# Key loop of a cross-attention kernel: one fp32 transpose of z, then the split; squares to normalised keys in whole tiles of 1024; G's lower half in fp32

**Profile.** One profiled execution on the slowest core, in us unless ns is written; L12 is line 12 of the kernel. 1 busy time (PEld: TensorE's weight loads), 2 busy tenths in 40 slices (PEclk: granted clock), 3 DMA queues, 4 the chain that ended last, 5 costly groups with the idle time before them and its releaser, 6 DMA issues.

```text
span 200.7 us, 3302 instructions
## 1 busy us (share of the span) xinstructions
PE 192.7 (96%) x818; PEld 129.3 (64%) x818; DVE 166.5 (83%) x469; ACT 142.6 (71%) x363; POOL 97.4 (49%) x138
## 2 busy tenths in 40 slices
PE   7499999999999999999999999999999999999984
PEld 2265556767667676676766767667665677775533
DVE  2799999999898998989989899898888996422571
ACT  2587878888897888978889788897896765403000
POOL 3105708986484664846648466484764443010020
PEclk9999999999999999999999999999999999999999
DMA  5969200101001010010100101000000000000000
GB/s 178 375 202 292 60 5 3 49 0 54 0 12 47 0 52 0 9 44 0 52 0 11 42 0 52 0 0 0 0 0 0 0 3 0 0 0 0 3 2 7
DMA packets 5882, 7.78 MB, mean 39 GB/s; under 512 B 488, under 2 KB 3432, under 8 KB 5872
## 3 DMA queue, kind: packets, MB, share of 16 engines
q1 hardware_dynamic: 5216, 5.74, 9.9%
q10 hardware_dynamic: 512, 1.08, 1.5%
q0 software_dynamic: 144, 0.85, 1.1%
HBM read 7.64 MB, written 0.03 MB: 38 GB/s over the span
## 4 chain that ended last, share of the span: by engine, by line
PE 92%; DVE 3%; DMA 2%; issue 0%; SPq 0%; POOL 0%; POOLq 0%; ACT 0%
PE ps L947 21%; PE ps L936 12%; PE ps L937 11%; PE ps L938 11%; PE ps L953 5%; PE ps L955 5%; PE ps L952 5%; PE ps L964 4%; PE ps L919 4%; PE ps L958 3%; DMA ctx_s<-in_ctx 2%; PE ps L987 1%; PE ps L1069 1%; PE ps L1086 1%; PE ps L1076 1%; PE ps L998 1%
## 5 line engine op out<-in xcount | busy, mean ns | idle before, releaser
L378 POOL TENSOR_TENSOR kn_lo<-kn,kn_hi 128x512 fp32r<-128x512 f32 x43 | 55.5, 1290 | 45.7 <-ACT kn_hi L500 45.7
L678 DVE TENSOR_REDUCE n<-k_sq 128x8 f32<-128x512 f32 x98 | 63.1, 678 | 10.3 <-ACT k_sq L517 10.0
L694 DVE SCALAR_TENSOR_TENSOR kn<-rinv,ps 128x512 f32<-128x512 f32 x98 | 66.8, 681 | 0.9
L517 ACT ACTIVATE k_sq<-ps 128x512 f32<-128x512 f32 x98 | 56.9, 596 | 10.8 <-PE ps L938 7.5
L947 PE MATMUL ps<-kn,z 128*128 128x512 f32 x98 | 50.1, 593 | 0.0
L936 PE MATMUL ps<-wk_lo,zT_hi 128*128 128x512 f32 x98 | 42.3, 431 | 0.0
L937 PE MATMUL ps<-wk_hi,zT_lo 128*128 128x512 f32 x98 | 38.8, 396 | 0.0
L938 PE MATMUL ps<-wk_hi,zT_hi 128*128 128x512 f32 x98 | 38.7, 395 | 0.0
L952 PE MATMUL ps<-kn_hi,z_lo 128*128 128x512 f32 x43 | 34.2, 796 | 0.0
L500 ACT ACTIVATE kn_hi<-kn 128x512 fp32r<-128x512 f32 x43 | 26.8, 623 | 0.0
L522 ACT ACTIVATE nrm<-n 128x8 f32<-128x8 f32 x98 | 19.8, 202 | 8.7 <-DVE n L678 8.0
(11 more groups left out here) (162 smaller groups left out, 198.3 us busy)
## 6 DMA issues: line engine op xcount, KB each, us to landing
ctx_s<-in_ctx SPq DMA_DIRECT2D x12, 256.0 KB, 2.7
row<-in_rows POOLq DMA_DIRECT2D x1, 832.0 KB, 7.3
wk_s<-in_wk ACTq DMA_DIRECT2D x2, 256.0 KB, 3.5
wq_s<-in_wq ACTq DMA_DIRECT2D x1, 512.0 KB, 6.6
w_s<-in_w SPq DMA_DIRECT2D x2, 256.0 KB, 6.4
fc_q<-in_fc SPq DMA_DIRECT2D x2, 256.0 KB, 7.9
wv_s<-in_wv SPq DMA_DIRECT2D x1, 512.0 KB, 5.0
wo_s<-in_wo SPq DMA_DIRECT2D x1, 512.0 KB
```

The lines of the kernel that those rows point to most:

```text
L378: nc.gpsimd.tensor_tensor(kn_lo[:, buf, :], kn[:, buf, HALF:INNER], kn_hi[:, buf, :].bitcast(F32), ALU.subtract).then_inc(kn_lo_ready, 1)
L517: nc.scalar.activation(k_sq[:, buf, half * HALF:(half + 1) * HALF], k_ps[buf][:, half, :], ACT.Square).then_inc(sq_ready, 1)
L678: nc.vector.tensor_reduce(n2[:, buf, half * HH:(half + 1) * HH], heads(k_sq[:, sq, :])[:, half * HH:(half + 1) * HH, :], AX_X, ALU.add).th ...
L694: nc.vector.scalar_tensor_tensor(heads(kn[:, buf, :])[:, h, :], rinv[:, buf, h].unsqueeze(2).broadcast_to([P, HH, XD]), 1.0 / TINY, k_ps[k ...
```

**Old kernel.**

- time, median of 3 runs: 203.18 us (201.98 to 203.43)
- the profiled execution's span: 200.7 us
- PE busy: 192.7 us, 96%
- DVE busy: 166.5 us, 83%
- ACT busy: 142.6 us, 71%
- POOL busy: 97.4 us, 49%
- chain that ended last: PE 92%, DVE 3%, DMA 2%
- DVE busy in 80 to 100 us: 19.28 of 20.00 us
- ACT busy in 80 to 100 us: 17.36 of 20.00 us
- granted TensorE clock in every 20 us stretch: 1.00

**Computes.**

```python
# x [1, 64, 128]: queries; ctx [1, 6272, 128]: the context, key and value rows alike
Kn = layernorm(ctx, ln1_g, ln1_b)                 # 6272 x 128
k  = split_heads(Kn @ wk)                         # 16 heads of 64: 1024 columns
v  = split_heads(Kn @ wv)
qn = q / max(norm(q), 1e-12);  kn = k / max(norm(k), 1e-12)      # per row and head
attn = einsum('bhqd,bhkd->bhqk', qn, kn)          # no softmax
out  = einsum('bhqk,bhkd->bhqd', attn, v)
x = x + (Q + out @ wo + bo, then layernorm, gelu MLP, residual)
x = x + small attention over the 64 rows;  x = x + small gated MLP
```

**Patch.**

- z is no longer split before the transpose. Four fp32 transposes per group give z transposed in one PSUM bank; ScalarE copies it to zT_hi (fp32r) and VectorE subtracts to get zT_lo. Before, ScalarE copied both.
- The split of z for G is one GpSimd pair of 128x512 per group (before: parts on GpSimd and on ScalarE).
- The head sums, the root, the reciprocal and the normalisation are one instruction each per tile, for all 16 heads (before: two each, for 8 heads). The squares stay two.
- The layer norm's shift (ln_mr, ln_c) is computed on VectorE, one tile after the variance; before, on GpSimd.
- G's lower half is one fp32 product on every tile, as before. The last product of the upper half (with kn_lo) is issued one tile later.

```diff
+        def split_from(j, last):
+            return HALF
...
-            def head_sums(s, sq, buf, half):
-                dve.wait_ge(sq_ready, s * 2 + (1 + half))
-                nc.vector.tensor_reduce(n2[:, buf, half * HH:(half + 1) * HH],
-                                        heads(k_sq[:, sq, :])[:, half * HH:(half + 1) * HH, :], AX_X,
-                                        ALU.add).then_inc(n2_ready, 1)
...
+            def head_sums(s, sq, buf):
+                dve.wait_ge(sq_ready, s * 2 + 2)
+                nc.vector.tensor_reduce(n2[:, buf, :], heads(k_sq[:, sq, :]), AX_X, ALU.add).then_inc(n2_ready, 1)
+            def inverse(s, buf):
+                dve.wait_ge(nrm_ready, s + 1)
+                nc.vector.reciprocal(rinv[:, buf, :], nrm[:, buf, :]).then_inc(rinv_ready, 1)
+            def normalise(s, kbuf, buf):
+                dve.wait_ge(rinv_ready, s + 1)
...
                     dve.wait_ge(g_added, s - KN + 1)
                 nc.vector.scalar_tensor_tensor(
+                    heads(kn[:, buf, :]), rinv[:, buf, :].unsqueeze(2).broadcast_to([P, XH, XD]), 1.0 / TINY,
+                    k_ps[kbuf].rearrange("p a (h d) -> p (a h) d", d=XD), ALU.min, ALU.mult).then_inc(kn_ready, 1)
```

The loop body of VectorE:

```diff
-                    if place == 0 and prepare:
-                        rstd(slot, GROUP, group)
-                    head_sums(s, (1 + j) % 2, (1 + j) % KN, 0)
...
-                    head_sums(s, (1 + j) % 2, (1 + j) % KN, 1)
-                    for half in range(2):
-                        inverse(s, (1 + j) % KN, half)
...
-                        normalise(s, (1 + j) % 2, (1 + j) % KN, half)
+                    head_sums(s, (1 + j) % 2, (1 + j) % KN)
+                    if not last:
+                        if place == 0:
+                            dve.wait_ge(ctx_in[1 - slot], i * 16 + 32)
+                        if place < 2:
+                            stats(1 - slot, range(2 * place, 2 * place + 2))
+                        if place == 2:
+                            aggregate(1 - slot, range(GROUP))
+                        if place == 3:
+                            z_scalars(1 - slot, GROUP, group + 1)
+                    inverse(s, (1 + j) % KN)
+                    normalise(s, (1 + j) % 2, (1 + j) % KN)
+                    if place == 2 and prepare:
+                        zT_low(slot, group + 3)
```

TensorE:

```diff
-            def transposes_split(slot, halves):
-                pe.wait_ge(z_lo_ready, halves)
-                for part, to in ((z_hi, zT_hi_ps), (z_lo, zT_lo_ps)):
-                    for j in range(GROUP):
-                        last = nc.tensor.transpose(to[:, j * P:(j + 1) * P], part[:, slot, j, :], ident_r[:, :])
-                last.then_inc(zT_ready, 1)
...
             def keys(s, buf, slot, place, set_no=None, lead=False):
...
+                if not (type(s) is int and s < 2):
+                    pe.wait_ge(kn_ready, s - 1)
                 for half in range(2):
                     if lead:
                         pe.wait_ge(wk_lo_ready, half + 1)
-                    if not (type(s) is int and s < 2):
-                        pe.wait_ge(kn_ready, s * 2 + (half - 3))
...
+            def add_high(s, buf, slot, place, at, group):
+                pe.wait_ge(kn_ready, s + 1)
+                if at:
+                    o, c = g_half(0)
+                    mm(o, z[:, slot, place, :], kn[:, buf, c], start=False, stop=False)
+                pe.wait_ge(kn_hi_ready, s - (FIRST_SPLIT - 1))
+                pe.wait_ge(z_lo_ready, group)
+                for half in range(at // HALF, 2):
+                    o, c = g_half(half)
+                    mm(o, z_lo[:, slot, place, :], kn_hi[:, buf, c], start=False, stop=False)
+                    last = mm(o, z_hi[:, slot, place, :], kn_hi[:, buf, c], start=False, stop=False)
+                last.then_inc(z_added, 1)
+            def add_low(s, buf, slot, place, at):
+                pe.wait_ge(kn_lo_ready, s - (FIRST_SPLIT - 1))
+                for half in range(at // HALF, 2):
+                    o, c = g_half(half)
+                    last = mm(o, z_hi[:, slot, place, :], kn_lo[:, buf, c], start=False, stop=False)
                 last.then_inc(g_added, 1)
...
-                        transposes_split(where(j + GROUP)[0], group * 2 + 2)
+                        transposes(where(j + GROUP)[0], group * GROUP + (2 * GROUP + 1))
```

More of the change, by code:

```diff
@@ L96, in build_kernel @@
         z_lo = sb("z_lo", [P, 2, GROUP, D], F32R)
-        ident_r = sb("ident_r", [P, P], F32R)
         zT_hi = sb("zT_hi", [P, 3, GROUP * P], F32R)
@@ L110, in build_kernel @@
         kn = sb("kn", [P, KN, INNER])
-        kn_hi = sb("kn_hi", [P, KN, HALF], F32R)
-        kn_lo = sb("kn_lo", [P, KN, HALF], F32R)
+        kn_hi = sb("kn_hi", [P, KN, INNER], F32R)
+        kn_lo = sb("kn_lo", [P, KN, INNER], F32R)
         fold_d = sb("fold_d", [P, 2])
@@ L182, in build_kernel @@
         k_ps = [ps[:, 2:4, :], ps[:, 4:6, :]]
-        zT_hi_ps = ps[:, 6, :].bitcast(F32R)
-        zT_lo_ps = ps[:, 7, :].bitcast(F32R)
         misc = ps[:, 7, :]
@@ L205, in build_kernel @@
         z_hi_ready = sem("z_hi_ready")
-        z_hi2_ready = sem("z_hi2_ready")
         z_lo_ready = sem("z_lo_ready")
-        ident_ready = sem("ident_ready")
         zT_ready = sem("zT_ready")
@@ L220, in build_kernel @@
         g_added = sem("g_added")
+        z_added = sem("z_added")
         fold_ready = sem("fold_ready")
@@ L350, in _, with z_whole, z_split, kn_low @@
             pool.wait_ge(one_zero_ready, 2)
[L352 to L365, removed]
+            def z_whole(group):
+                pool.wait_ge(z_ready, group * GROUP + (GROUP + 1))
+                if not (type(group) is int and group < 3):
+                    pool.wait_ge(g_added, group * GROUP + (1 - GROUP))
+            def z_split(slot, group):
+                nc.gpsimd.tensor_scalar(z_hi[:, slot, :, :], z[:, slot, :, :], 1.0, 0.0, ALU.mult,
                                         ALU.add).then_inc(z_hi_ready, 1)
[L368 to L372, removed]
+                pool.wait_ge(z_hi_ready, group)
+                nc.gpsimd.tensor_tensor(z_lo[:, slot, :, :], z[:, slot, :, :], z_hi[:, slot, :, :].bitcast(F32),
                                         ALU.subtract).then_inc(z_lo_ready, 1)
-            def kn_low(s, buf):
+            def kn_low(s, buf, at):
                 pool.wait_ge(kn_hi_ready, s - (FIRST_SPLIT - 1))
-                nc.gpsimd.tensor_tensor(kn_lo[:, buf, :], kn[:, buf, HALF:INNER], kn_hi[:, buf, :].bitcast(F32),
+                nc.gpsimd.tensor_tensor(kn_lo[:, buf, at:INNER], kn[:, buf, at:INNER], kn_hi[:, buf, at:INNER].bitcast(F32),
                                         ALU.subtract).then_inc(kn_lo_ready, 1)
@@ L439, in body @@
                     s = i * BODY + (1 + j)
-                    slot, place = where(j + GROUP)
-                    group = i * 2 + (j // GROUP + 1)
-                    prepare = not (last and j >= GROUP)
-                    if place == 0 and prepare:
-                        z_shift(slot, group)
-                    if not first or j > GROUP:
[L446 to L451, removed]
+                    slot, place = where(j)
+                    if place == 0 and not (first and j == 0):
+                        z_split(slot, i * 2 + j // GROUP)
+                    if place == 3 and not (last and j > GROUP):
+                        z_whole(i * 2 + (j // GROUP + 1))
+                    if not first or j > GROUP:
+                        kn_low(s - 1, j % KN, split_from((j - 1) % BODY, last and j > 0))
                     if first:
@@ L479, in group_std @@
             def group_std(slot, count, group):
-                act.wait_ge(var_ready, group + 2 if type(group) is int and group < 2 else group * 3)
+                act.wait_ge(var_ready, group + 2)
                 nc.scalar.activation(ln_std[:, slot, 0:count], mv[:, slot, 0:count, 1], ACT.Sqrt, bias=eps_c(0),
@@ L489, in zT_high, with kn_high @@
                                      ACT.Copy).then_inc(hi_ready, 1)
[L491 to L500, removed]
+            def kn_high(s, buf, at):
+                act.wait_ge(kn_ready, s + 1)
+                nc.scalar.activation(kn_hi[:, buf, at:INNER], kn[:, buf, at:INNER], ACT.Copy).then_inc(kn_hi_ready, 1)
             def make_z(slot, places, group):
                 act.wait_ge(zc_ready, group + 2)
+                if not (type(group) is int and group < 3):
+                    act.wait_ge(z_lo_ready, group - 2)
                 for j in places:
-                    if not (type(group) is int and group < 2):
-                        act.wait_ge(g_added, group * GROUP + (j + 2 - 2 * GROUP))
+                    if type(group) is int and group == 2:
+                        act.wait_ge(g_added, j + 2)
+                    elif not (type(group) is int and group < 2):
+                        act.wait_ge(z_added, group * GROUP + (j + 1 - 3 * GROUP))
```

(119 more changed lines are left out.)

**Effect.** The edit cost 4.7% of the run time.

The change made the kernel slower: 213.6 us (median of 4 runs, 212.7 to 217.2) against 203.3 us, a ratio of 1.047 with a 95% interval of 1.038 to 1.056. That is above the range of the prediction (201.0 to 207.3 us).

A forecast was written before the change was run, and what follows sets the result against it. The prediction took VectorE to become the bound at 12.6 us a group, over TensorE's 12.3 us. It summed 203.2 + 1.3 (11 groups) + 0.4 (end), less what slack absorbs, to 204.3 us, range 201.0 to 207.3.

The forecast's parts named there:

- What bounded the kernel before: Key loop: TensorE the bound at about 12.5 us a group of four tiles, VectorE close behind.
- Nothing of ScalarE's or GpSimd's relief is on the path: Key loop: work taken off ScalarE and GpSimd was claimed to change nothing in the time.
- The prediction's own figure for such a tile, 2.87 us: VectorE per tile: sum and normalisation 1.2 us each, root 0.20 us, reciprocal as equal, plus hand-overs; 11.5 us a group.
- VectorE's sum a group, 12.6 us: Key loop: VectorE's work for four tiles, making it the bound, 0.1 to 0.15 us above the kernel before.
- The new subtraction: VectorE, for zT_lo: adds about 0.55 us a group.
- The shift: Layer norm's shift, now on VectorE: adds about 0.3 us a group.
- The round trip through the root: Once per tile, root between sum and normalisation with no second half hiding it; statistics and aggregates mostly fill the hole.
- The shorter transposes: TensorE: four fp32 transposes about 0.44 us instead of eight at 0.64 us; 0.2 us less a group if TensorE bounds.
- The end, 0.4 us: Last tile's keys are normalised whole before G's last product, about 0.4 us later.
- The start: Whole-tile work ahead of zT_lo may cost as much as the end, about 0.4 us, partly behind filler products.
- slack: Unsized allowance at the close of the sum: the added costs less what slack absorbs give 204.3 us.
- The other side, 201.4 us: Rival: VectorE packs into 12.2 us a group, TensorE stays the bound, shorter transposes arrive in full; no separate chance given.

**Why the prediction was wrong.**

The prediction said 204.3 us; the kernel took 213.6 us. The main cause of the outcome: with one sum for the whole tile, sum, root, ScalarE's other work and both squares became one closed chain from tile to tile, longer than TensorE's 2.97 us. Whole tiles alone, put into the kernel before with nothing else changed, took 212.7 us (1.047 of before, as the full change), and with one of two z activations moved ahead of the root in that kernel, 206.5 us (1.016). In the changed kernel this chain is the larger of two parts. Its groups of four tiles took 13.56 us, where the kernel before took 12.54 us; with one z ahead of the root 12.91 us; with only the layer norm's shift back on GpSimd 13.05 us; with both 12.42 us, and then the whole time was 1.004 of before.

- **What bounded the kernel before: right.** TensorE at 12.5 us a group, VectorE close behind. The pace was 12.54 us.
- **"Nothing of ScalarE's or GpSimd's relief is on the path": the step that failed.** It was true of ScalarE's work as a sum and was taken to say that ScalarE could be left out. The prediction added up VectorE's chain and took the squares as ready when the sum could start. ScalarE was 58% busy in the changed kernel and still set two tiles of four (3.38 and 3.27 us), because its squares stood behind a root that waits for the whole sum, and behind two z that take 0.88 us together. With one z moved to where ScalarE waited anyway, these tiles took 3.02 us each, and the kernel 207.9 us. The prediction's own figure for such a tile, 2.87 us and a little for the statistics, fits that closely: VectorE's chain was costed right there, and the other chain was not looked at. It is worth 0.65 us of the 1.02 us a group.
- **VectorE's sum a group, 12.6 us: too small, mainly by one term.** Sum and normalisation were estimated at 1.2 us and measured 1.21 and 1.22 us. The new subtraction was put at 0.55 us; its tile takes 3.53 us where a tile with neither it nor the shift's last two steps takes 2.92 us, so 0.6 us. The shift was put at 0.3 us; it costs 0.52 us (3.44 us on VectorE, 2.92 us with it on GpSimd), and its last instruction takes 0.56 us where it took 0.17 us at its shortest. With these two terms at their measured size the sum is 12.9 us a group (12.6 + 0.22 + 0.05), and the kernel with one z moved, where VectorE does not wait for the squares in the loop's steady part and was busy 19.5 to 19.6 of 20 us, took 12.91 us. That is the other 0.37 us of the 1.02 us a group, of which the prediction had 0.1 to 0.15 us.
- **The round trip through the root, which whole tiles expose, inside VectorE's 2.87 us: counted about right.** It is no loss by itself: the kernel with one z ahead of the root and the shift on GpSimd keeps the round trip of every tile and took 1.004 of the time before. The statistics and aggregates do fill that hole, as predicted; in that kernel VectorE waits 0.20 us for the root in the one tile that has neither.
- **The shorter transposes: right in mechanism.** The prediction had 0.44 us for four; the trace has 0.36 us against 0.64 us. They can count only where TensorE is the bound, and it no longer was.
- **The end, 0.4 us: small either way.** TensorE waits 0.27 us for the last normalised keys before the last products. The start was not measured apart. The prediction's sum is 203.2 + 1.3 + 0.4 = 204.9 us, and the 0.6 us that it took off for slack came from no row.
- **The other side, 201.4 us, if VectorE's work packed more tightly,** needed VectorE at 12.2 us a group. Even with one z ahead of the root and the shift on GpSimd it was 12.42 us.

The Trainium skill, in "Perfetto Trace Analysis", section "Identifying the Most-Contended Engine", takes the engine with the highest occupancy as the one to improve first. By that rule VectorE (82%) comes well ahead of ScalarE (58%). The runs agree with it for the shift, and disagree for two tiles of four: moving one of ScalarE's instructions, removing none, gave 5.8 us.

What halves were worth can be put plainly. Before, the first half's sum could start with the first square done, and the first root ran under the second sum, so ScalarE's remaining work lay beside VectorE's. In the timeline of the kernel before, the two squares run from 106.02 to 107.32 us, the two sums from 106.74 to 108.04 us, and the first root at 107.74 us:

```profile
106.02 1.30 ACT L517 ACTIVATE k_sq<-ps 128x512 f32<-128x512 f32 x2 [0.17 <-PE ps L938]
...
106.74 1.30 DVE L678 TENSOR_REDUCE n<-k_sq 128x8 f32<-128x512 f32 x2
...
107.74 0.20 ACT L522 ACTIVATE nrm<-n 128x8 f32<-128x8 f32 x1
```

Merging two instructions saves little for that: two sums of a tile took 1.28 us together before (1.27 to 1.30 us between 100 and 112 us), the merged one 1.21 us.

The Trainium skill, in "VectorE: DVE Perf Modes", section "The TRN2 errata", states that an instruction pays a fixed term once, and gives (N+151)/0.96 ns for an fp32 tensor_tensor, 691 ns at 512. An estimate from it is 1224 ns at 1024, two fixed terms of 157 ns becoming one. The durations in the trace agree for the normalisation (681 and 1221 ns). But two sums back to back took 1.28 us where their mean durations (0.678 us each) add up to 1.36 us, so they already overlapped by 0.08 us, about half of that term, and merging gained only about 0.07 us a pair.

**What to carry to other kernels.**

When two engines hand a tile to and fro, write down the order of both queues around the loop and add up each closed chain, not only each engine's work: the chain here was sum 1.22, root 0.21, two z 0.88 and two squares 1.05 us, and no engine's busy share shows it. Merging half-tile steps into one lengthens that chain for every queue that takes part, so move what does not depend on the merged step to where the other engine waits for it (one z under the sum gave 5.8 us). Small instructions on the engine that is nearly full are best put where another engine is idle: two of 128x4, moved from VectorE to GpSimd, gave 0.51 us for each group of four tiles.

**What the runs showed of the hardware.**

A tiny instruction of VectorE can last until a large one of GpSimd ends. The last step of the layer norm's shift works on 128x4 elements and took 0.17 us at its shortest, but 0.56 us as a median and 0.97 us at most. Timelines of the changed kernel, VectorE and then GpSimd, at the same moment:

```profile
100.62 0.56 DVE L639 TENSOR_SCALAR ln_c<-ln_mr 128x4 f32<-128x4 f32 x1
```

```profile
100.54 0.62 POOL L360 TENSOR_SCALAR z_hi<-z 128x512 fp32r<-128x512 f32 x1
```

Both end together, at 101.18 and 101.16 us. It is the same with the step before it at the start of that kernel, which took 1.26 us (VectorE's end at 17.42, GpSimd's at 17.39 us), and in the changed kernel with sums, root and normalisation by halves again. There the step before it took 0.53 us and ended at 109.92 us, as did GpSimd's z_hi, and the last step took 0.88 us:

```profile
110.44 0.88 DVE L645 TENSOR_SCALAR ln_c<-ln_mr 128x4 f32<-128x4 f32 x1
```

```profile
110.00 1.29 POOL L363 TENSOR_TENSOR z_lo<-z,z_hi 128x512 fp32r<-128x512 f32 x1
```

VectorE's end is at 111.32 us, GpSimd's at 111.29 us. The Trainium skill, in "SBUF — State Buffer", section "SBUF: two separate sides", states that VectorE and GpSimd share one pair of ports as an exclusive lock, taken by whichever starts first for its whole instruction, and that a VectorE instruction is concerned if it runs in a two-port mode or has two SBUF inputs, the latter only against a GpSimd instruction that reads SBUF. These four pairs of ends agree with it, to 0.03 us. In the kernel where only the shift moved to GpSimd, its two steps take 0.20 us each on GpSimd; how much of that run's gain is the lock (0.39 us a group by the durations) and how much the instructions themselves was not measured apart.
